# Tile 1's last attention spread over six PSUM banks, with its masks as stages of their own ahead of the q3 projection

**Profile.** The page is one execution under the profiler, slowest core; times in us unless marked ns, Lnnn a source line. Parts: engine busy times, 40 slices in busy tenths (PEclk is TensorE's granted clock), DMA queues, the critical chain, the costliest instruction groups (busy, mean ns, idle before and its releaser), DMA issues. The chain is left out here.

```text
span 240.0 us, 4336 instructions; the slowest of 8 cores (230.6 to 240.0 us)
## 1 busy us (share of the span) xinstructions
PE 215.9 (90%) x1750; PEld 159.5 (66%) x1750; DVE 145.4 (61%) x303; ACT 86.7 (36%) x188; POOL 66.4 (28%) x75
## 2 busy tenths in 40 slices
PE   8849988989969999998969999989998997889985
PEld 7438666778857777775856688765484884436764
DVE  1213946473665932986886845997658928036575
ACT  2412354456084056231033446330348381140510
POOL 8000040410022152467013312467001812063303
PEclk9988999999999999999999999999999999955899
DMA  6998998000031000000000000000000000000101
GB/s 170 108 299 239 333 339 276 21 3 3 0 108 70 3 0 0 0 3 0 0 4 1 0 0 3 0 0 3 1 0 4 0 3 0 0 3 0 44 3 44
DMA packets 5236, 12.51 MB, mean 52 GB/s; under 512 B 2272, under 2 KB 3168, under 8 KB 4704
## 3 DMA queue, kind: packets, MB, share of 16 engines
q1 hardware_dynamic: 5216, 12.23, 17.6%
HBM read 11.71 MB, written 0.52 MB: 51 GB/s over the span
## 5 line engine op out<-in xcount | busy, mean ns | idle before, releaser
L1234 POOL TENSOR_TENSOR region<-region 128x512 f32<-128x512 f32 x16 | 20.3, 1271 | 20.1 <-DVE region L1474 20.0
L528 PE MATMUL pw<-region,wb 128*128 128x256 f32 x96 | 23.1, 387 | 0.0
L554 PEld LDWEIGHTS pw<-region 128*32 128x32 f32 (+1 forms) x448 | 14.8, 147 | 9.1 <-issue 6.2
L1290 DVE RECIPROCAL region<-pw 128x256 f32<-128x256 f32 x8 | 14.0, 1751 | 11.1 <-PE pw L554 11.0
L554 PE MATMUL pw<-region 128*32 128x64 f32 (+2 forms) x448 | 19.4, 273 | 1.2 <-ACT region L1165 0.9
L528 PEld LDWEIGHTS pw<-region,wb 128*128 128x128 f32 x96 | 17.4, 190 | 4.3 <-issue 2.3
L1281 DVE TENSOR_REDUCE mx<-pw 128x8 f32<-128x1024 f32 (+1 forms) x10 | 12.2, 1217 | 13.3 <-PE pw L554 13.3
L1474 DVE TENSOR_TENSOR_SCAN region<-pw,region 128x256 f32<-128x256 f32 x32 | 20.0, 671 | 0.0
L604 PE MATMUL pw<-wa,region 128*128 128x128 f32 x128 | 16.7, 284 | 1.1 <-ACT region L1014 0.6
L604 PEld LDWEIGHTS pw<-wa,region 128*128 128x128 f32 x128 | 15.1, 147 | 3.2 <-issue 2.7
L1247 POOL TENSOR_TENSOR region<-region,mx 128x1024 f32<-128x1024 f32 x6 | 11.3, 1900 | 17.2 <-DVE mx L1281 17.2
(11 more groups left out here) (177 smaller groups left out, 390.3 us busy)
## 6 DMA issues: line engine op xcount, KB each, us to landing
wb<-in_wb SPq DMA_DIRECT2D x1, 2240.0 KB, 18.2
wb<-in_wb SPq DMA_DIRECT2D x1, 2112.0 KB, 23.7
wb<-in_wb SPq DMA_DIRECT2D x1, 1152.0 KB, 24.6
hT<-in_h SPq DMA_DIRECT2D x2, 512.0 KB, 8.8
region<-in_nat SPq DMA_DIRECT2D x1, 1024.0 KB, 4.8
wa<-in_wa SPq DMA_DIRECT2D x1, 824.0 KB, 12.1
rows<-in_rows SPq DMA_DIRECT2D x1, 640.0 KB, 13.0
region<-in_x SPq DMA_DIRECT2D x2, 256.0 KB, 18.2
```

Of the source, the lines that this page charges most:

```text
L528: last = mm(out[:, m, :], weight(k)[:, m * P:(m + 1) * P], rhs(k), start=(k == 0), stop=(k == 1))
L554: return mm(out, lhs, rhs, start=first, stop=last, skip_group_check=True)
L1234: G.tensor_tensor(ab[t][i % 4][:, :, :, :], st[t][i % 2][:, :, :, :], r, ALU.mult).then_inc(pd_ok[t], 1)
L1290: V.reciprocal(rc[layer][t][:, p, :], score_banks(layer)[(1, 2)[p]][:, 0:2 * P]).then_inc(o_rc, 1)
```

**Timings so far.**

| | before |
|---|---|
| times of three runs, us | 251.42, 240.96, 249.97 (median 249.97) |
| profiled execution, us | 241.79 |
| its span (core 2, the slowest), us | 240.0 |
| spans of cores 0 to 7, us | 232.9, 231.9, 240.0, 235.4, 232.0, 230.9, 230.6, 237.1 |
| granted clock of cores 0 to 7 | 0.993, 0.991, 0.964, 0.978, 0.992, 1.000, 1.000, 0.971 |
| busy on core 2: TensorE, VectorE, ScalarE, GpSimd | 90%, 61%, 36%, 28% |

**Computes.**

```python
def reference(x, ctx, ...):
    x = L0(ctx, x, mask0, ...)      # latent attention and MLP
    x = L1(x, ctx, ...)             # token mixing with a scan over the state, then a gated feed-forward
    x = L2(x, ctx, ...)             # single-head attention over ctx, x + alpha * delta
    return L3(x, ctx, mask3, ...)

def L3(hidden, enc, mask, Wq, bq, Wk, bk, Wv, bv, Wo, bo, gamma, beta):
    q, k, v = hidden @ Wq + bq, enc @ Wk + bk, enc @ Wv + bv      # q: 32 heads, k and v: 8
    scores = einsum('bkgld,bksd->bkgls', q, k) / sqrt(8) + mask
    out = einsum('bkgls,bksd->bkgld', softmax(scores), v)
    y = out @ Wo + bo + hidden
    return layernorm(y) * gamma + beta
```

**Patch.** Tile 1's last attention gets a bank table of its own. Its quarters (p, j) lie in the banks 0 and 1, 2 and 3, 4 and 5, and again 0 and 1; its turned scores, values and sums get banks by tables too. Its first mask waits for the middle layer's end (`x1_ok`), its second for tile 0's first division, its third for tile 0's second division; the fourth is still written once the first quarter is copied. The masks become two stages for each tile (`M`, the second has work for tile 1 only), placed ahead of `q3` as the one stage was. The turns of tile 1's first pair wait for the copies of the quarters in their banks and no longer for the second pair's subtraction. The order of the other stages on every engine is unchanged, and tile 0 keeps its banks.

```diff
+    "M": [("mask1", 0), ("mask1", 1)],
-    "C": [(n, 0) for n in ("cturn", "fk", "fr", "fv", "x2turn", "l2s", "l2p", "l2o", "x3turn", "mask1", "q3")]
+    "C": [(n, 0) for n in ("cturn", "fk", "fr", "fv", "x2turn", "l2s", "l2p", "l2o", "x3turn", "q3")]
     + attention(1) + [("norm3", 0)],
...
     "PE": (
...
-        "CbbbCCbbbbbbbCCkbbbCCbbbbbbbCbkCbbCbkCcbCcccCcCcCccCcccccCCcccccc"
+        "CbbbCCbbbbbbbCCkbbbCCbbbbbbbCbkMMbbCbkCcbCcccCcCcCccCcmmcccCCcccccc"
...
+        SCORE_BANKS = {(0, 0, 0): (0, 1, 2, 3), (0, 0, 1): (0, 1, 2, 3), (0, 1, 0): (0, 1, 2, 3), (0, 1, 1): (0, 1, 2, 3),
+                       (1, 0, 0): (2, 3, 4, 5), (1, 0, 1): (2, 3, 4, 5), (1, 1, 0): (0, 1, 2, 3), (1, 1, 1): (4, 5, 0, 1)}
+        TURNED_BANKS = {**SCORE_BANKS, (1, 1, 0): (2, 3, 4, 5), (1, 1, 1): (2, 3, 0, 1)}
+        VALUE_BANK = {(0, 0): (0, 3), (0, 1): (0, 3), (1, 0): (2, 5), (1, 1): (4, 2)}
+        SUM_BANK = {(0, 0): (1, 2), (0, 1): (1, 2), (1, 0): (3, 4), (1, 1): (5, 3)}
...
                 for j in range(2):
-                    if p == 1:
-                        pe.wait_ge(*((s_ok[0], 2 * a + j + 1) if layer == 0 else (cp_ok, len(COPIED) * t + j + 1)))
-                        if layer:
-                            mask_scores(p, j, t)
+                    if p == 1 and layer == 0:
+                        pe.wait_ge(s_ok[0], 2 * a + j + 1)
+                    elif p == 1 and t == 0:
+                        pe.wait_ge(cp_ok, j + 1)
+                        mask_scores(p, j, t)
+                    elif p == 1 and j == 1:
+                        pe.wait_ge(cp_ok, len(COPIED) + 1)
+                        mask_scores(p, j, t)
...
             def turn_scores(layer, a, p, t):
...
-                    if p == 1:
+                    if layer and t:
+                        if p == 0:
+                            pe.wait_ge(cp_ok, len(COPIED) + 2 + j)
+                        elif j == 0:
+                            pe.wait_ge(e_sb, 4 * a + 1)
+                    elif p == 1:
                         pe.wait_ge(e_sb, 4 * a + j + 1)
                     elif layer == 0:
                         pe.wait_ge(s_ok[1], 2 * a + j + 1)
...
                 elif name == "mask1":
-                    pe.wait_ge(ld_heads, 16)
-                    pe.wait_ge(m3_ok, t + 1)
-                    if TURN[1, t]:
+                    if i == 0:
+                        pe.wait_ge(ld_heads, 16)
+                        pe.wait_ge(m3_ok, t + 1)
+                    if i == 0 and t == 0:
                         pe.wait_ge(o_sb, 2 * TURN[1, t])
-                    pe.wait_ge(kv_ok[1], 8)
-                    for j in range(2):
-                        mask_scores(0, j, t)
+                        pe.wait_ge(kv_ok[1], 8)
+                        for j in range(2):
+                            mask_scores(0, j, t)
+                    elif i == 0:
+                        pe.wait_ge(x1_ok, TILES)
+                        mask_scores(0, 0, t)
+                        pe.wait_ge(o_sb, 2 * TURN[1, 0] + 1)
+                        mask_scores(0, 1, t)
+                    elif t:
+                        pe.wait_ge(o_sb, 2 * TURN[1, 0] + 2)
+                        mask_scores(1, 0, t)
...
                 elif name == "value1":
-                    pe.wait_ge(e_sb, 4 * TURN[1, t] + 3 + i)
+                    pe.wait_ge(e_sb, 4 * TURN[1, t] + ((3, 4), (2, 4))[t][i])
```

More of the change, by code:

```diff
@@ L117 @@
         "AAAAAAAWaAAAAWaaAAaAAAaAaAABaaBBBaBaBaBBBaBBaBKBBKBaaBBBBBBBBBBBBBBBBBBaBaBBBaaWBBbBbbbbbbbbbbbCbbbC"
-        "bbbbCbbCCbbbCbbbbbbbbCkCbbbbbKbbCCkbkCcCccCccCccCCcccCcccccCCcccc"
+        "bbbbCbbCCbbbCbbbbbbbbCkCbbbbbKbbCMMkbkCcCccCccCccCCccmmCcccccCCcccc"
     ),
@@ L121 @@
         "AAAAAaAAAAAaAaWAAaAaAAAAWaBaAaaBBaaBBBBBBBBBBBBBaBBBBBBBaBBBBaBBBaBBBaBBBBaBbaabbbBBbbKKbKbbCbbbbbbb"
-        "bbbCbbbWbbCCbbbCCbkbbbbbCCbbbbCkbCbCkCcCcccCcCcccccCccCCbcCcccccc"
+        "bbbCbbbWbbCCbbbCCbkbbbbbCCbbbbCkbMMbCkCcCcccCcCccccmmCccCCbcCcccccc"
     ),
@@ L125 @@
         "AAaAAAAAAAAaAAAAAAAaWWAaaaaCaaABaKBBKaBaBacKaBBBBBCCcCBaBBBBBBBBBBBBcBcBBBWkBBkBkBBBCBBcBBBaBaaabBbb"
-        "bbbbbCbcbbbbbbbbbbbbbbbbbbbbbbCbbbbCbbcCCCbbbCCCcccCCcCcCccccccCc"
+        "bbbbbCbcbbbbbbbbbbbbbbbbbbbbbbCbbbbCbbcCMMCbbbCCCccmmCCcCcCccccccCc"
     ),
@@ L129 @@
         "aAaBaaABaWaABAABAAAaWBaABaBAAAaAAAaBAaWaAABBABaBBBBBBBBBBBbBbBBaBbBBKBBCabbBbaBCBbBbaKaBCBbbBBBbbCbb"
-        "bbbBbbbbbbbbKbbbCbCkbbbbbCCCCbccCbccCccbkkCccCbCcccccCbccbCcCccCc"
+        "bbbBbbbbbbbbKbbbCbCkbbbbbCCCMMbccCbccCccbkkCccCbCcmmcccCbccbCcCccCc"
     ),
@@ L355, in build, with scores @@
         vx = [pw[:, 2 * t:2 * t + 4, :].rearrange("p g (a n) -> p g a n", a=2) for t in range(TILES)]
[L357 to L363, removed]
+        SCORE_BANKS = {(0, 0, 0): (0, 1, 2, 3), (0, 0, 1): (0, 1, 2, 3), (0, 1, 0): (0, 1, 2, 3), (0, 1, 1): (0, 1, 2, 3),
[3 more added lines that the diff above has]
+        SUM_BANK = {(0, 0): (1, 2), (0, 1): (1, 2), (1, 0): (3, 4), (1, 1): (5, 3)}
+        def scores(layer, t, p, j, banks=SCORE_BANKS):
+            first = banks[layer, t, p][2 * j]
+            return pw[:, first:first + 2, :]
         def flat(t):
@@ L556, in max_scores @@
             def max_scores(layer, a, p, t):
-                four = score_banks(layer)
+                four = [ps[n] for n in SCORE_BANKS[layer, t, p]]
                 if layer == 0 and p == 0:
@@ L588, in mask_scores @@
                     half = slice(S * e, S * e + S)
-                    into(score_banks(1)[2 * j + e][:, :], both[half, :], m3[t][half, 2 * p:2 * p + 2, :].unsqueeze(2).broadcast_to([S, 2, 4, S]), True, False)
+                    into(ps[SCORE_BANKS[1, t, p][2 * j + e]][:, :], both[half, :], m3[t][half, 2 * p:2 * p + 2, :].unsqueeze(2).broadcast_to([S, 2, 4, S]), True, False)
             def turn_scores(layer, a, p, t):
-                four = score_banks(layer)
+                four = [ps[n] for n in TURNED_BANKS[layer, t, p]]
                 for j in range(2):
                     pe.wait_ge(*((s_ok[p], 2 * a + j + 1) if layer == 0 else (s3_ok[p][j], t + 1)))
-                    if p == 1:
+                    if layer and t:
[4 more added lines that the diff above has]
+                    elif p == 1:
                         pe.wait_ge(e_sb, 4 * a + j + 1)
@@ L605, in turn_scores @@
                     last.then_inc(e_ps, 1)
-            VALUE_BANK, SUM_BANK = (0, 3), (1, 2)
             def values(layer, p, t):
-                out, sums = score_banks(layer)[VALUE_BANK[p]], score_banks(layer)[SUM_BANK[p]]
+                out, sums = ps[VALUE_BANK[layer, t][p]], ps[SUM_BANK[layer, t][p]]
                 for v in range(2):
@@ L983, in stage @@
                     warm(NEXT[name, i, t], WARM[name, i, t])
-                for part, do in (("W", part_w), ("A", part_a), ("B", part_b), ("K", part_c), ("C", part_c)):
+                for part, do in (("W", part_w), ("A", part_a), ("B", part_b), ("K", part_c), ("M", part_c), ("C", part_c)):
                     if (name, i) in STAGES[part]:
@@ L1013, in weights @@
                             at = slice(256 * i, 256 * i + 256)
-                            last = A(pt[0][t][p][:, pair, at], scores(0)[:, pair, at], ACT.Exp, bias=mk[t][:, 2 * p + i:2 * p + i + 1])
+                            last = A(pt[0][t][p][:, pair, at], scores(0, t, p, j, TURNED_BANKS)[:, :, at], ACT.Exp, bias=mk[t][:, 2 * p + i:2 * p + i + 1])
                     else:
-                        last = A(pt[1][t][p][:, pair, :], scores(1)[:, pair, :], ACT.Exp)
+                        last = A(pt[1][t][p][:, pair, :], scores(1, t, p, j, TURNED_BANKS), ACT.Exp)
                     last.then_inc(e_sb, 1)
@@ L1172, in part_c @@
                         act.wait_ge(a_ps, 4 * TURN[1, t] + 2 * i + j + 1)
-                        A(pt[1][t][i][:, pair, :], scores(1)[:, pair, :], ACT.Copy).then_inc(cp_ok, 1)
+                        A(pt[1][t][i][:, pair, :], scores(1, t, i, j), ACT.Copy).then_inc(cp_ok, 1)
                 elif name == "exp1":
@@ L1278, in maxima @@
                     less = pt[layer][t][p][:, pair, :].rearrange("p r (g s) -> p r g s", g=g)
-                    src = less if copied else scores(layer)[:, pair, :].rearrange("p r (g s) -> p r g s", g=g)
+                    src = less if copied else scores(layer, t, p, j).rearrange("p r (g s) -> p r g s", g=g)
                     greatest = mx[:, pair, g * p:g * p + g]
@@ L1289, in divide @@
                 dve.wait_ge(o_ps, 4 * a + 2 * p + 1)
-                V.reciprocal(rc[layer][t][:, p, :], score_banks(layer)[(1, 2)[p]][:, 0:2 * P]).then_inc(o_rc, 1)
+                V.reciprocal(rc[layer][t][:, p, :], ps[SUM_BANK[layer, t][p]][:, 0:2 * P]).then_inc(o_rc, 1)
                 dve.wait_ge(o_ps, 4 * a + 2 * p + 2)
@@ L1293, in divide @@
                 V.tensor_tensor(oA[layer][t][:, :, p * P:(p + 1) * P].rearrange("p k (b s) -> p b k s", b=2),
```

(2 more changed lines are left out.)

**Estimate beforehand.** The prediction took the slowest core's half-clock dip, and VectorE's waits in tile 1's last attention, to set the end: 241.8 - 6.5 - 1.3 = 234.0 us, put at 235.0 for some dip remaining; range 231.0 to 247.0 us.

**Effect.** Run time went down by 3.9%.

| | before | changed |
|---|---|---|
| time, median of 6 runs, us | 250.69 | 233.03 |
| lowest, us | 240.96 | 232.21 |
| ratio of times, 95% interval | 1 | 0.9606 [0.9513, 0.97] |
| profiled execution, us | 241.79 | 233.31 |
| spans of the cores, us | 230.6 to 240.0 | 227.1 to 231.5 |

The changed kernel is 3.9% faster by the ratio.

The account below looks back on a forecast made before the run.

Parts of the forecast that it names:

- The main cause: TensorE around tile 1's last scores: closing two of three idle gaps likelier than not spares most cores the half-clock dip, 6.5 us.
- What half clock cost: Slowest core, clock 0.50 from 212 to 217 us: ends 9.4 us later, 2.94 us lost earlier, so the dip costs 6.5 us.
- The shorter chain: Tile 1's last attention: VectorE's 1.03 us wait and most of 0.39 us before the reciprocal go, about 1.3 us off.
- The step that failed: Ahead of q3: one pulled-forward pair of masks, about 1.1 us, fills the 1.15 us gap, so q3 starts when it did.
- The rest came nearly as said: VectorE in tile 1: 1.03 us wait before the third maximum goes, and most of 0.39 us before the first reciprocal.
- a rest of the fall: Clock dip on some core: part of it may stay, so 235 us is forecast instead of 234.0.
- the fall still there: Case that the clock dip stays: only the chain's 1.3 us is gained, 240.5 us; within 2% had chance 0.38.
- The feared turn to slower: Behind the pulled-forward output projection: TensorE's gaps move there, more cores dip, end another 6.5 us later, about 247 us; slower 0.12.

**Why the prediction was right, and which terms of it were off.**

**The main cause, predicted and shown.** In the kernel before, TensorE's clock fell to half (0.50 of 2.4 GHz) on some cores while tile 1's last scores were made, and in the profiled execution the slowest of the eight cores was one of them. Ahead of that TensorE stood idle three times: 1.15 us ahead of tile 1's first masks, 0.93 us ahead of its first scores (behind q3), and 1.09 us behind those scores. The prediction held that the fall follows these gaps, and that closing the first and the third keeps most cores from it. In the changed kernel the first is gone, the third is 0.26 us, and no core fell. When the kernel before got nothing but five dummy products in its gaps of 1.15 and 1.09 us, it took 235.1 us and none of 32 cores fell, beside 241.07 us and 23 of 126 cores without them (a core counts as fallen at a mean clock of 0.955 to 0.98). When the changed kernel got both waits back, 29 of 76 cores fell and it took 237.5 us instead of 233.0; 1.3 us of that is the longer way from the start of tile 1's transposes to the end, which took 28.66 us instead of 27.33 on cores at full clock, and the rest goes with the falls. The new PSUM banks are the means by which the gaps close; the clock does not depend on them.

The Trainium skill, page "TensorE: Matmul & The Clock Gate", section "A second HAM failure mode: psum-queue depth-cycling", tells of a bf16 kernel that cycles through PSUM banks and whose short idles between groups of products make the clock go down and up. By that rule short idles of TensorE can bring the clock down, and not only long waits for a DMA; this trace agrees in that 0.93 and 1.09 us were enough, but here the clock goes down once and not to and fro.

**What half clock cost.** The prediction took 6.5 us, from one core that ended 9.4 us behind another of which it had lost 2.9 us earlier. VectorE's waits in that core, in the timeline of the kernel before, show the same sum:

```profile
216.18 1.22 DVE L1281 TENSOR_REDUCE mx<-region 128x16 f32<-128x1024 f32 x1 [2.92 <-ACT region L1173]
...
219.08 1.23 DVE L1281 TENSOR_REDUCE mx<-pw 128x16 f32<-128x1024 f32 x1 [1.68 <-PE pw L554]
...
228.96 1.76 DVE L1290 RECIPROCAL region<-pw 128x256 f32<-128x256 f32 x1 [3.11 <-PE pw L554]
```

7.71 us of waits, where the core at full clock had 1.03 and 0.39: 6.3 us more. In the profiled execution of the kernel before the price goes with the length of the fall. From the start of tile 1's transposes to the last operation of VectorE, the five cores at full clock took 29.26 to 29.29 us; core 3, which was at half clock for 10.2 us, took 34.17, and cores 2 and 7, at half for 13.7 us, took 35.68 and 35.69. So 6.5 us is the price of a long fall (6.4 by this stretch), and core 3 paid 4.9. Over 19 executions the fallen cores' median span was 5.5 us above that of the others, and the median time of the kernel came down by 6.0 us (241.07 to 235.1) when the dummy products kept the clock up.

**Which gap.** The prediction named two gaps, ahead of the masks and behind the scores, as closed, and did not say which of them counts. The wait behind the scores, put back alone, brought 20 of 84 cores down (237.1 us); the one ahead of the masks, put back alone, brought none of 36 (233.8 us). Together they brought 29 of 76, a larger share, but whether the first adds to the second is not settled by these counts. The 0.93 us gap behind q3 was never closed and did no harm alone, so the gap behind the scores was never tried without it: the two stand 1.2 us of products apart. With the wait ahead of the masks put back there are two gaps as well, 1.04 and 0.93 us, but 4.8 us apart. That their nearness is what counts is not shown by a run of its own.

**The shorter chain: mis-sized.** The prediction had 1.3 us off the chain at full clock; it is 1.94. From the transposes to the last operation an undisturbed core took 29.26 us before (199.10 to 228.36) and 27.32 us after (199.07 to 226.39). Core 6 before, transposes, q3 and last operation:

```profile
199.10 0.66 PE L541 MATMUL pw<-wa,region 128*128 128x128 f32 x4
...
202.81 1.99 PE L528 MATMUL pw<-region,wb 128*128 128x256 f32 x8
...
227.88 0.48 DVE L1571 SCALAR_TENSOR_TENSOR region<-region,rstd_C,rows 128x256 f32<-128x256 f32 x1 [0.44 <-POOL rstd_C L1197]
```

The step that failed is that q3, the projection that tile 1's scores wait for, would start when it did, because a pair of masks of about 1.1 us would fill the gap of 1.15 us. It starts 0.34 us earlier, 3.37 instead of 3.71 us behind the start of the transposes: the masks now start 1.21 us earlier, and the pair of masks pulled ahead of q3 costs only 0.87 us. A pair by itself takes 1.13 us in the traces, but eight of these products in a row take 1.99 us and twelve 2.85: a further pair adds 0.86. The rest came nearly as said: 1.13 us where VectorE waited 1.03 for the third copy, and 0.47 where it waited 0.39 for its first reciprocal, now held by its own work.

**The sum.** 241.8 - 6.5 - 1.9 = 233.4 us; the profiled execution of the changed kernel took 233.3. The forecast of 235.0 carried the short chain term, and 1 us for a rest of the fall that did not come. That the sum closes so well is in part luck: it starts from one execution, 241.8, and one core's price for the fall; a later set of 19 executions happened to have a median of 241.07. The stated range, 231 to 247, would have held with the fall still there (240.5), so it is the counts of fallen cores that bear the mechanism out.

**The feared turn to slower** was that the pulled-forward work leaves its gaps to a later place, where more cores fall. None of 44 cores of the changed kernel fell. Its timeline has a gap of 0.77 us between the two groups of turns behind tile 0's output projection, where the second waits for GpSimd; it did no harm.

**What to carry to other kernels.**

Where one of eight cores sets the time, compare the granted clock of the cores stage by stage before counting engine time: here the falls cost the kernel about three times what the shorter chain gave (6.0 us against 2.0). In this kernel two gaps of about 1 us, 1.2 us apart among small products, were enough; filling such gaps with dummy products is a one-line test before any buffer is moved. In the sum for work that joins a running group, take what the group grows by and not the work's length by itself: the kernel before already showed 1.13 us for one pair of masks and 1.99 us for two, so 0.86 us for the pair that was moved.

**What the runs showed of the hardware.**

The fall is not certain for a core: with the gaps present it came in 20 of 84 cores (the gap behind the scores put back), 29 of 76 (both put back) and 23 of 126 (the kernel before). With eight cores that was enough for the time of the slowest: 13 of the 19 executions of the kernel before had at least one such core. The traces of these kernels hold nine falls. Each began during the 1.09 us gap or up to 2.2 us behind its end, and the clock then stayed at half for 6.8 to 13.7 us, while TensorE, once the gap was over, was busy all the time (5.00 of 5.00 us in the windows that lie inside a fall).

On two chips the clock had a third level, 0.81, on some cores to the end of the execution: from about 190 us with the kernel before (its gap behind the scores filled) and with the changed kernel, and from 176 us with the changed kernel that had both waits back. It came on pairs of neighbouring cores: 2 and 3, 4 and 5 in the first, 0 and 1, 2 and 3, 6 and 7 in the second, 4 and 5 in the third, where both fell from it to 0.50 and came back to it; the other cores were at 1.00 apart from such falls. The Trainium skill, page "TensorE: Matmul & The Clock Gate", section "Seeing it yourself", tells of a peak-current limit that takes a whole die to 13/16 of the clock once three of its cores run dense products. The level agrees with the 0.81 measured here; that it takes the whole die does not, as cores 0 and 1 kept 1.00 beside 2 and 3, and the traces decide. That this limit is the cause of the level here is not shown by any run.
